# Gated cross-attention with a tree-routed layer, one core: batch 0's front in halves of heads, maxima 20 units ahead, one piece of projection per unit

**Profile.** One profiled execution on the slowest core, in us unless ns is written; L12 is line 12 of the kernel. 1 busy time (PEld: TensorE's weight loads), 2 busy tenths in 40 slices (PEclk: granted clock), 3 DMA queues, 4 the chain that ended last, 5 costly groups with the idle time before them and its releaser, 6 DMA issues.

```text
span 631.0 us, 10092 instructions
## 1 busy us (share of the span) xinstructions
PE 478.1 (76%) x3247; PEld 307.2 (49%) x3247; DVE 328.2 (52%) x936; ACT 200.9 (32%) x418; POOL 153.3 (24%) x173
## 2 busy tenths in 40 slices
PE   2728758867889679887888870097997989759998
PEld 1414434433654345544454550066775856346776
DVE  3263737356467655686556558025556565223333
ACT  1202024344333334344335400024443443113222
POOL 2153500260002700000000004743554345720000
PEclk9987759978999799999789985579999999869999
DMA  8157760043600218000600387355767856320001
GB/s 246 49 165 160 187 123 1 2 135 86 116 1 17 87 45 159 1 3 29 173 2 3 71 177 186 129 172 185 248 221 217 228 182 215 106 67 26 25 26 42
DMA packets 61300, 68.03 MB, mean 108 GB/s; under 512 B 6401, under 2 KB 56638, under 8 KB 61246
## 3 DMA queue, kind: packets, MB, share of 16 engines
q1 hardware_dynamic: 54423, 54.24, 32.6%
q0 software_dynamic: 4608, 12.59, 6.5%
q10 hardware_dynamic: 2218, 0.56, 0.4%
HBM read 40.20 MB, written 26.87 MB: 106 GB/s over the span
## 4 chain that ended last, share of the span: by engine, by line
PE 54%; DVE 15%; issue 11%; DMA 6%; SPq 5%; ACTq 4%; ACT 3%; DVEq 1%; another core or an unknown queue 1%
PE ps_pv L799 5%; DVE MX L1128 5%; PE ps_max L1000 5%; DMA QK<-MT 4%; PE ps_exp L781 4%; SPq L398 4%; PE ps_max L760 3%; PE ps_exp L943 3%; PE ps_max L958 3%; PE ps_a L971 3%; PE ps_d L1019 3%; PE ps_d L738 2%; PE ps_d L971 2%; PE ps_exp L988 2%; PE ps_d L695 2%
## 5 line engine op out<-in xcount | busy, mean ns | idle before, releaser
L1128 DVE TENSOR_REDUCE MX<-ps_max 128x1 f32<-128x384 f32 (+3 forms) x176 | 110.9, 640 | 99.5 <-PE ps_max L764 97.5
L614 ACT ACTIVATE PT<-ps_exp 128x512 f32<-128x512 f32 (+1 forms) x176 | 94.6, 560 | 163.1 <-PE ps_exp L786 152.7
L496 POOL DMA_INDIRECT xs_dram<-XS,POSI x48 | 47.1, 982 | 204.9 <-DVE POSI L1336 166.3
L781 PE MATMUL ps_exp<-QK 99*128 99x512 bf16 (+3 forms) x256 | 67.3, 316 | 22.4 <-DMA QK<-MT 22.4
L760 PE MATMUL ps_max<-QK 96*128 96x128 bf16 (+3 forms) x256 | 69.6, 324 | 8.8 <-DVE MX L1128 8.3
L467 POOL TENSOR_TENSOR Q<-Q,PARTS 128x512 f32<-128x512 f32 x16 | 18.5, 1157 | 154.2 <-ACT PARTS L549 152.6
L781 PEld LDWEIGHTS ps_exp<-QK 99*128 99x128 bf16 x256 | 22.9, 100 | 63.6 <-DMA QK<-MT 29.7
L799 PE MATMUL ps_pv<-PT,VA 128*32 128x128 f32 (+3 forms) x512 | 52.7, 478 | 0.0
L661 ACT ACTIVATE PT<-ps_max,B1T 64x128 f32<-64x128 f32 x93 | 34.0, 365 | 51.3 <-PE ps_max L958 27.7
L943 PE MATMUL ps_exp<-ident,Q 128*128 128x128 f32 x192 | 27.4, 287 | 28.6 <-DMA Q<-xs_dram 28.6
L764 PE MATMUL ps_max<-maskb,identb 128*128 128x128 bf16 x256 | 45.8, 231 | 0.0
(11 more groups left out here) (178 smaller groups left out, 806.7 us busy)
## 6 DMA issues: line engine op xcount, KB each, us to landing
QK<-parts_dram SPq DMA_DIRECT2D x48, 256.0 KB, 7.0
ys_dram<-PARTS SPq DMA_DIRECT2D x45, 256.0 KB
parts_dram<-PARTS SPq DMA_DIRECT2D x16, 384.0 KB, 2.5
Q<-xs_dram SPq DMA_DIRECT2D x24, 256.0 KB
X<-in_x_dram SPq DMA_DIRECT2D x4, 512.0 KB, 10.1
out_dram<-X SPq DMA_DIRECT2D x16, 128.0 KB, 1.7
XS<-in_ctx_dram SPq DMA_DIRECT2D x3, 512.0 KB, 4.4
QK<-in_L_ffn_q_w_dram SPq DMA_DIRECT2D x1, 1024.0 KB
```

What stands on the lines that cost most here:

```text
L496: nc.gpsimd.indirect_dma_start(out=xs_dram[s][:, :], out_offset=bass.IndirectOffsetOnAxis(ap=POSI[:, c:c + 1], axis=0), in_=XS[:, t, :], i ...
L614: nc.scalar.activation(PT[:, grp % 2, heads[0]:heads[-1] + 1, START[j]:START[j] + w], ps_exp[:, k % EXP_BANKS, 0:w * len(heads)].rearrange ...
L781: nc.tensor.matmul(ps_exp[:, k % EXP_BANKS, w * a:w * (a + 1)], k_of(b, HG * hg + h, ROWS_MAX, P * j, P * (j + 1)), q_of(b, HG * hg + h, R ...
L1128: nc.vector.tensor_reduce(MX[:, b % 2, hg, i, heads[0]:heads[-1] + 1], ps_max[:, k % MAX_BANKS, 0:w * len(heads)].rearrange("p (h s) -> p ...
```

**Timings so far.**

- three runs: 630.76, 633.11, 635.38 us; median 633.11
- profiled execution: 632.93 us, its span 631.0
- busy in the span: PE 478.1 us (76%), its weight loads 307.2, VectorE 328.2 (52%), ScalarE 200.9 (32%), GpSimd 153.3 (24%)

**Task.**

```python
qh = heads(layernorm(x) @ Wq.T + bq); kh = heads(ctx @ Wk.T + bk); vh = heads(ctx @ Wv.T + bv)
s  = where(causal, qh @ kh.T * HD**-0.5, -inf)
x  = x + tanh(g_xattn) * (softmax(s) @ vh @ Wo.T + bo)
n  = layernorm(x)
q, k, v = (leaf_network(t, n, leaf=route(t, n)) for t in trees)
x  = x + tanh(g_ffn) * softmax(q @ k.T / 16) @ v
```

**Change tried.** Constants: `LEAD` 18 to 20, so that `MINUS_AT` goes from (6, 17, 28, 39) to (4, 15, 26, 37); the order of context and input turns is swapped.

```diff
-XT_AT, CT_AT, Q_AT, K_AT = 1, 18, 21, 24
+NORM_AT = 16
+CT_AT, XT_AT, Q_AT, K_AT = 17, 19, 22, 24
-LN_AT, X2T_AT, NODE_AT = 16, 30, 34
+LN_AT, X2T_AT, NODE_AT = [None, 27, 16, 16], 30, 34
+X2T_LATE, NODE_LATE = 0, 2
```

The front on PE, and the projections by halves in the loop (ScalarE evacuates these one unit after the low half, VectorE two units after it):

```diff
-            for b in range(2):
-                turn_x(b)
-                turn_ctx(b)
-                project_q(b)
-                project_k(b)
-                project_v(b)
+            turn_ctx(0)
+            turn_w(0)
+            turn_w(1)
+            turn_x(0)
+            project_q(0)
+            project_k(0)
+            turn_w(2)
+            turn_x(1)
+            project_v(0)
+            turn_w(3)
...
+            turn_ctx(1)
+            hold(12)
             for n in range(LEAD):
                 max_unit(0, n)
                 if n == NU + 2:
                     minus_max(0)
+                    project_q(1)
+                if n == NU + 4:
+                    project_k(1)
+            project_v(1)
...
+                    for half in range(2):
+                        if b and n == O_AT + half:
+                            project_o(b - 1, [half])
+                        if b + 2 < B:
+                            if n == CT_AT + half:
+                                turn_ctx(b + 2, [half])
...
+                            if n == Q_AT + half:
+                                project_q(b + 2, [half])
+                            if n == K_AT + half:
+                                project_k(b + 2, [half])
+                    if b == 2 and n == X2T_LATE:
+                        second_norm_pe(0)
+                    if b == 2 and n == NODE_LATE:
+                        node_scores_pe(0)
```

`hold(12)` is twelve bf16 products of 512 columns into a bank that the next unit overwrites. Batch 0 comes back in two sets of twelve transfers, 8 heads each; a maximum of the low 8 heads waits for the first set alone:

```diff
+            def first_bounce_in():
+
+                for m in range(2):
+                    sp.wait_ge(first_out[m], 32)
+                    for s, used in enumerate((Q_PARTS, K_PARTS)):
+                        for g, n in enumerate(used):
+                            sp.dma_start(QK[g:ROWS:len(used), 0, s, H // 2 * S * m:H // 2 * S * (m + 1)].rearrange(
...
-                if n == 0:
-                    pe.wait_ge(qk_in[b % 2], 16 * 12 * (b // 2 + 1))
+                if b == 0 and n in (0, NU * NG // 2):
+                    pe.wait_ge(first_in[n // NU // 2], 16 * 12)
```

```diff
-                for dst in (Q32[:, c, :], PARTS[:, c, 0, :]):
-                    last = nc.vector.tensor_scalar(dst, ps_d[:, :], QSCALE[s], bias[:, s, 1:2], ALU.mult, ALU.add)
-                last.then_inc(d_free, 1)
+                link(nc.vector.tensor_scalar(PARTS[:, c, 0, :], ps_d[:, :], bias[:, s, 1:2], None, ALU.add))
+                nc.vector.scalar_tensor_tensor(out=Q32[:, c, :], in0=ps_d[:, :], scalar=bias[:, s, 1:2],
+                                               in1=PARTS[:, c, 0, :], op0=ALU.add, op1=ALU.subtract).then_inc(d_free, 1)
+
+            def split(what, c):
+                dve.wait_ge(d_free, turn[what] + 1)
+                link(nc.vector.tensor_copy(PARTS[:, c, 1, :], Q32[:, c, :]))
+                nc.vector.tensor_tensor(PARTS[:, c, 2, :], Q32[:, c, :], PARTS[:, c, 1, :],
+                                        ALU.subtract).then_inc(parts_dve, 1)
```

```diff
+                    if b == 0:
+                        for step in range(2 * k, min(2 * k + 2, LN_STEPS)):
+                            row_stats(2 * TB, T, step)
                     if b + 2 < B:
+                        if k == NORM_AT:
+                            norm_in(b + 2)
```

More of the change, by code:

```diff
@@ L234, in build @@
         parts_ready = sem("parts_ready")
+        parts_dve = sem("parts_dve")
         parts_out = [sem(f"parts_out{n}") for n in range(2)]
+        first_out = [sem(f"first_out{n}") for n in range(2)]
+        first_in = [sem(f"first_in{n}") for n in range(2)]
         qk_in = [sem(f"qk_in{n}") for n in range(2)]
@@ L284, in build @@
             if ahead:
-                uses += front(ahead, ["ct", "q", "k"])
+                uses += front(ahead, ["ct", "xt", "q", "k"])
             uses += [("d", ("t", b, 1)), ("a", ("m", NG * b + 3))]
-            if b:
+            if b >= 2:
                 uses += scores(b - 1)
@@ L470, in split @@
                                             ALU.subtract).then_inc(parts_ready, 1)
-                    pool.wait_ge(parts_ready, 4 * b + c + 1)
+                    pool.wait_ge(parts_ready, parts_done(b, c))
             split(0)
@@ L565, in evac_q @@
                 else:
-                    act.wait_ge(parts_ready, 4 * b)
-                    act.wait_ge(parts_out[0], 32 * b)
-                    act.wait_ge(parts_out[1], 32 * b)
+                    act.wait_ge(parts_ready, parts_done(b - 1))
+                    for n in range(2):
+                        act.wait_ge(parts_out[n] if b > 1 else first_out[n], 32 * max(1, b - 1))
                 evac_parts(("q", b, 0), 0, 0)
@@ L817, in turn_ao, with project_o @@
                     transposes(("aot", b, k), [AO[:, t, P * k:P * (k + 1)] for t in range(TB)])
-            def project_o(b):
-                for u in range(2):
+            def project_o(b, halves=range(2)):
+                for u in halves:
                     ps = claim(pe, ("o", b, u))
@@ L1166, in evac_aot, with evac_back @@
                 evac(("aot", b, 1), copy(AOT[:, 1, :], ps_d[:, :]))
-            def evac_back(b):
+            def evac_back(b, halves=range(2)):
                 dve.wait_ge(tanh_done, 1)
@@ L1174, in evac_back @@
                 dve.wait_ge(xb_ready, b + 1)
-                for u, (ps, full, free) in enumerate(((ps_d, d_full, d_free), (ps_a, a_full, a_free))):
+                for u in halves:
+                    ps, full, free = ((ps_a, a_full, a_free), (ps_d, d_full, d_free))[u]
                     pair = X[:, TB * b + 2 * u:TB * b + 2 * u + 2, :]
@@ L1198, in _ @@
             dve.wait_ge(bias_in, 32)
-            nc.vector.tensor_scalar(bias[:, 0, :], bias[:, 0, :], QSCALE[0], None, ALU.mult).then_inc(bias_done, 1)
+            nc.vector.tensor_scalar(bias[:, 0, :], bias[:, 0, :], HD ** -0.5, None, ALU.mult).then_inc(bias_done, 1)
             dve.wait_ge(bias_done, 1)
+            evac_xt(0)
+            dve.wait_ge(x_in[1], 16)
+            for step in range(LN_STEPS):
+                row_stats(TB, 2 * TB, step)
+            evac_q(0)
+            split(("q", 0, 1), 1)
+            evac_k(0)
+            split(("k", 0, 1), 3)
+            norm_in(1)
+            evac_xt(1)
             dve.wait_ge(small_in, 16 * SMALLS)
-            evac(("w", 1), copy(WKT[:, :, :], wide))
+            evac_v(0)
             evac(("w", 3), copy(WOT[:, :, :], wide))
             evac(("node", 0), copy(NODET[:, :, :], ps_d[:, 0:KT * SETS * NODES].rearrange("p (a s) -> p a s", a=KT)))
-            evac_xt(0)
-            evac_ct(0)
-            evac_q(0)
-            evac_k(0)
-            evac_v(0)
-            for b in range(1, B):
-                dve.wait_ge(x_in[b], 16)
-            for step in range(LN_STEPS):
-                row_stats(TB, T, step)
-            norm_in(1)
-            evac_xt(1)
             evac_ct(1)
-            evac_q(1)
-            evac_k(1)
-            evac_v(1)
             for k in range(LEAD):
                 maxima(k)
+                if k == NU + 3:
+                    evac_q(1)
+                if k == NU + 5:
+                    evac_k(1)
+            evac_v(1)
+            for b in range(2, B):
+                dve.wait_ge(x_in[b], 16)
             w = SETS * LEAVES
@@ L1275, in _ @@
                         evac_aot(b - 1)
-                    if b and k == O_AT + 2:
-                        evac_back(b - 1)
+                    for half in range(2):
+                        if b and k == O_AT + 1 + half:
+                            evac_back(b - 1, [half])
+                    if b == 0:
+                        for step in range(2 * k, min(2 * k + 2, LN_STEPS)):
+                            row_stats(2 * TB, T, step)
                     if b + 2 < B:
+                        if k == NORM_AT:
+                            norm_in(b + 2)
+                        if k == CT_AT + 2:
+                            evac_ct(b + 2)
                         if k == XT_AT + 2:
                             evac_xt(b + 2)
-                        if k == CT_AT + 2:
-                            evac_ct(b + 2)
                         if k == Q_AT + 2:
```

193 lines of the change are left out of this document (103 added, 90 removed).

**Effect.** New time over old: 0.943, so faster.

The changed kernel takes 597.81 us, the median of four runs (592.37 to 598.08), against 631.93 (630.32 to 635.38) for the kernel before on the same chip: a ratio of 0.943, 95% interval 0.936 to 0.950. Its profiled execution took 597.57 us with a span of 595.8. The forecast was 586, its range 569 to 610, and the result lies in the range. Profiled against profiled, 632.93 to 597.57, the gain is 35.4 us of 47.3 forecast.

A forecast was written before the change was run, and what follows sets the result against it. PE was taken to bound attention, with its gaps the rest; its own queue held the front up to 67 us. From 632.93, 16.3 for the front and 31 for attention gave 585.6 us, range 569 to 610.

The forecast's parts named there:

- Lead: Attention: minus maxima turned at unit 4 instead of 6 leave 3 of 14.8 us of waits, -11.8.
- Pieces: Attention: one piece per unit cuts waits for bank d (-6.5), the output projection's evacuation (-4.2) and bank a (-2.4 us).
- Rival (a): Attention: gaps move rather than go, each piece waiting some tenths for its bank; gain 10, total 607 us; chance 0.18.
- Rival (b): Attention: clock stays at 2.4 GHz once gaps over 2 us go; gain 45, total 571 us; chance 0.12.
- Rival (d): Batches 0 to 3: 22 separate pieces each bring a gap and slow clock, +66 against 40 gained; 659 us; chance 0.04.
- Statistics: Batch 0: eight tiles moved there take 2.7 us in one VectorE unit, against two free banks; +1 us.
- Turned outputs: Attention: their evacuation stands behind the split of the maxima, one unit before PE needs it; 1.2 in three batches, +3.6 us.
- Clock: Attention: 38 us at 1.2 GHz lost about 15; half given back, -7 us, bounds 0 and -15.
- Front: Before attention: first maxima at 45.5 instead of 67.1, first scores at 71.6 instead of 87.9; gain 16.3 us.
- Rival (c): Front: GpSimd's transfer issues held behind VectorE's norms, 2.68 us each, parts 22.6 late; 608 us; chance 0.07.
- Rival (e): Front held by something taken as hidden (reads of the first half), only attention gains; 602 us; chance 0.09.
- Maxima to scores: Front: 20 maxima 13.5, minus maxima 0.6, q and k of batch 1 7.2, v 4.8; sum 26.1 us.

The follow-up runs named there:

- the issues alone: Changed kernel with both pieces of each turn and projection issued in one unit again, evacuations left in place: 601.48 us, 0.949 of the kernel before.
- the adds late: Changed kernel with GpSimd's output-bias additions for batches 2 and 3 held until batch 0's second norm is done: 587.60 us, 0.929 of the kernel before.

**Why the prediction came out as it did.**

The time lies in the range, 12 us above the forecast. That it lies there is in part luck, for the sum held by its total and not by its terms: the lead alone gave what was forecast for the whole of attention, the spacing of the pieces some us on top, and the second norm's move and the eight tiles of statistics, one without a price and one priced at 1, took away more than that: 242.7 us of attention against 236.6 with the lead alone.

**Lead: -11.8 forecast, -31 measured alone,** of which 8 are PE's busy time, so belong with the clock's -7. The term counted only the wait for minus maxima, which went as forecast (3.3 left against 3). It left out that the lead takes the split of the maxima away from the unit ahead of the k evacuation, and that the waits for maxima fall with it (6.1 to 1.1). So the -6.5 for PARTS that the forecast gave to spacing the pieces belongs mostly to the lead: 8.7 fell to 5.5 with it, on two banks.

**Pieces: -6.5, -4.2 and -2.4 forecast, 3.7 to 7.4 measured for the issues alone.** The direction was right. Rival (a), gaps that move rather than go, is seen in part: the waits for maxima are 12.2 in the changed kernel, and most of that is the collision and the statistics. Rival (b) had the clock right: with the adds late no wait over 2 us is left in batches 1 and 2, and their granted clock is 1.00. Rival (d), a gap behind every piece, is refuted: its places cost 2.9, 2.2 and less.

**The second norm's move: no term in the forecast, 6 to 10 measured.** The forecast priced the first norm at unit 16 ("hidden") and has no term for the second one's move to unit 27. It didn't ask what GpSimd does at unit 27 (its adds at L522), nor whether that touches VectorE. This is the largest term that was missed, and it is as large as most of the gap between 586 and 597.8.

**Statistics: +1 forecast, 3.05 + 1.33 measured.** The two free banks were to cover what stands in that unit; it is 2.70 us for the statistics and 0.64 more for their aggregation, against 0.64 us for a maximum. Yet the term is not a gain to be had alone, since the minus maxima would be late next.

**Turned outputs: +3.6 forecast, 2.3 measured.** The 1.5 us of waits that the output projection was to keep came to 2.2.

**Clock: -7 forecast;** PE's busy time fell by 5.6. Together with 20 us of idle time less (24 forecast) that is the 25.

**Front: first maxima 45.5 forecast, 47.66 measured, by other steps.** The small transfers took 0.55 us each, not 1.27. Rival (c) and, with it, the price that I worked out from the Trainium skill's SBUF — State Buffer, "A bandwidth-pool intuition that's wrong (but worth ruling out)", are not seen here: the issues keep their 0.55 while VectorE works. Some of what that gave was lost again to GpSimd, whose splits make two steps of batch 1's statistics six times as long (last section). And the maxima are not held by the parts at all, but by the 12 products that the forecast let end at 43 to 45. Rival (e) is thus wrong in its reason: no read of the first half was waited for. Without the hold the front gains 16.3 us (87.89 to 71.59). That this is the forecast's figure is luck: maxima start 3.9 us earlier than forecast and take 3.9 longer to the scores.

**Maxima to scores: 26.1 forecast, 29.3 measured.** The pieces were priced at 1.8 each from the end of the front of before, but q of batch 1 takes 3.78 + 2.52, all or part of it at the lower clock, 2.7 more than two pieces at 1.8 each. The kernel before had shown it: its own first piece of that q, at 52.37, takes 3.21 us, and the forecast read only the 1.88 of the third, at 57.14.

**Behind attention: 275 forecast, 276.2 measured.** Between the kernels here it lies between 270.4 and 278.5 with the same code. The granted clock there is 0.91 in the four shortest and 0.88 in the longest, which goes with it; why the clock differs isn't settled.

**The signs.** Seen as forecast: minus-maxima waits under 4 us (3.3) and the length behind attention; the clock of 0.95 was reached in three batches of four. Not seen: scores near 72, and no wait over 2 us in attention (4.3, 3.05 and 2.5 stood there).

**What to carry to other kernels.**

Before a step is moved, list what every other engine does at its new place, and read the smallest operations there: a step of 0.17 us that takes 1 or 2 us in one place is a collision that no list of waits names. Test a number such as a lead by itself, for it can hold most of what a large change gives. When a wait goes, look at what is issued just before the next one: small transfers that are waited for belong ahead of megabytes that are not.

**What the runs showed of the hardware.**

GpSimd's tensor operations hold up VectorE's small steps from SBUF to SBUF. In the front of the changed kernel, VectorE's chain of 128 x 4 steps (the GpSimd operations beside it stand with the result, from 17.58 to 20.69):

```profile
17.79 1.00 DVE L1111 TENSOR_TENSOR y<-y,nt 128x4 f32<-128x4 f32 x1
18.82 0.16 DVE L1105 TENSOR_TENSOR nt<-y 128x4 f32<-128x4 f32 x1
...
19.71 0.99 DVE L1111 TENSOR_TENSOR y<-y,nt 128x4 f32<-128x4 f32 x1
```

The step of 17.79 ends at 18.79, GpSimd's first operation at 18.77; that of 19.02 at 19.48, its cast at 19.46; that of 19.71 at 20.70, its third at 20.69. In the adds, 187.38 + 1.70 = 189.08 and 189.12 + 2.26 = 191.38, beside 186.70 + 4.65 / 2 = 189.03 and 191.35; in the kernel before, 205.44 + 1.16 = 206.60 beside 205.42 + 1.15 = 206.57. So each of these small steps ends about when the GpSimd operation does within which it began, and one that begins just before (18.82) is not held. Larger ones are held too: VectorE's own split of q in the changed kernel's front takes 0.80 and 1.52 us (22.32 and 23.15), and 0.43 and 0.69 for k a little later. Three kinds of step beside GpSimd are not held: those that read PSUM (0.25 and 0.43 in the adds), the norm's statistics (1.40 us for four tiles from 184.43 on, beside splits from 183.55 to 186.62, and 1.39 at 13.94 with none beside them), and their aggregation (0.38 at 185.87, as at 15.37). GpSimd can be the one that waits. In the kernel with the adds late, its first step of a split takes 1.62 us instead of 1.15, because VectorE's operation on two SBUF tensors began first:

```profile
22.26 0.69 DVE L1152 TENSOR_TENSOR PARTS<-Q,PARTS 128x512 bf16<-128x512 f32 x1
22.35 1.62 POOL L507 TENSOR_TENSOR Q<-Q,PARTS 128x512 f32<-128x512 f32 x1 [0.41 <-ACT PARTS L573]
```

The Trainium skill, SBUF — State Buffer, "SBUF: two separate sides", says that the two engines share a pair of ports as an exclusive lock, which whoever starts first keeps for the whole instruction, and that on VectorE's side it concerns its faster modes and operations with two inputs in SBUF. These rows agree with that, as far as they can: in which mode an operation ran, no row shows. The prediction had read the section for GpSimd's transfers alone, where nothing was seen of it, and not for its arithmetic, where it cost 6 to 10 us.

Matmuls put in only to fill PE (the hold) raised the clock for the first maxima (0.39 instead of 0.63 us), did not keep it up for the projections 11 us later (3.78 with and without), and cost 6 us.
